# Attention over 1024 tokens in fp32: another order of the set-up, a fold of the last denominators by a small product, and the last additions on two engines

## The chip, the cores and the metric

The kernel runs on one core of one Trainium2 chip. The metric is the device time of one execution in microseconds; lower is better. The kernel before takes 1792.73 us, the median of 3 runs (1791.67 to 1793.33). The engines of the core are TensorE (PE in the profile, with PEld for its weight loads), VectorE (DVE), ScalarE (ACT), GpSimd (POOL) and SyncE (SP), which issues the large transfers.

## The reference

For 32 images x of 256 channels and 32 x 32 pixels, an attention over the 1024 pixels of each image, and a skip connection. All of it is in float32.

```
qkv = einsum('oc,bchw->bohw', w_in, x) + b_in        # w_in 768 x 256
q, k, v = split(qkv, 3)
scores = einsum('bchw,bcHW->bhwHW', q, k) / sqrt(256)
attn = softmax(scores over the 1024 keys)
h = einsum('bhwHW,bcHW->bchw', attn, v)
out = einsum('oc,bchw->bohw', w_out, h) + b_out + x
```

## The kernel before, in words

**Weights folded once.** The set-up turns the weights into two products: `at` = Wk-transposed by Wq, so that the scores of an image are x-transposed by g with g = `at` applied to x, and `wv` = Wv and Wout multiplied, so that the values come out already projected. Small one-column products make the bias terms: `gq` (added to g), `cqk` and the extra column of `wv` (the score bias of each key, `sk`), and `fb` (the output's bias, added to x as the residual). These products are float32; on TensorE each appears as two instructions in the profile. The loads stand in SP's queue in the order `wout`, the q and k part of `win` (512 KB), the first image (two halves), the v part of `win` (256 KB), the second image; the biases go through ACT's queue.

**Split numbers.** Everything in the image loop is a pair of a rounded part `hi` and a rest `lo`, and each product is three passes (lo by hi, hi by lo, hi by hi). ACT makes `hi`, and VectorE or POOL makes `lo` by a subtraction.

**One image.** An image b is worked in two halves j of 512 queries. TensorE makes 12 projections into a ring of four PSUM banks (`project`, L622 in `product`), 8 score tiles of 128 keys by 512 queries for each half (`scores`, also L622), and the value products (`values`, L668) into two banks `pv`. ACT moves scores into `s`; VectorE keeps a running maximum over the key tiles in the PSUM bank `mx` (`max_step_of`, L434 and L438), brings it to all partitions (`maximum_everywhere`), and subtracts it (`subtract_max`, L495); ACT takes the exponential (L362) and rounds it to `e_hi` (L369); POOL subtracts to get `e_lo` (`split_p`, L258), and sums the exponentials over the key tiles into `dsum` (`sum_chunk`, L265; `sum_pair`, L271). VectorE makes of `dsum` a denominator for each query: a transpose by 32 x 32 blocks and a reduction (`quad_sum`, L469 and L471), three copies between quarters of the partitions and four small reductions (`gather_sum`, L477 and L480), a reciprocal (`invert`, L485), and a transpose of a broadcast (`spread_rden`, L490). It scales the output (`scale_output`, L522), and POOL adds the residual (`add_residual`, L277). The order on each engine is written out by hand, and every engine executes its queue in order. TensorE's order is: scores of half 0, values of the last image's half 1, scores of half 1, values of half 0, projections of the next image.

**The set-up on TensorE.** After four transposes of `wout` (L686) the order is: `gq` columns and the key-bias column, the `cqk` column, the `fb` columns, then `at` into `ring[1]`, then `wv` into `ring[2]` and `ring[3]` (all at L677 in `weights`). VectorE takes each out of PSUM in that order (L528 to L545).

**The end.** For the last image's last half there is no next image to hide behind. ACT takes the exponential and rounds chunk by chunk; VectorE splits P itself (L501, its own `split_p`) between the steps of `divide` for half 0; then it goes through `divide` for half 1, whose values stand in `ring`, and adds the residual in two pieces (L601). One store of 512 KB ends the kernel. POOL sums both halves and adds the residual of half 0.

Of the kernel before, what the change touches and what calls it, by code (L numbers as in the profile page):

```python
# [31 lines left out]
def attention_program(nc, x, w_in, b_in, w_out, b_out, out):  # L32
# [65 lines left out]
    w_in_v = w_in.rearrange("(t p) c -> p t c", p=P)  # L98
    w_out_v = w_out.rearrange("(t p) c -> p t c", p=P)
    b_in_v = b_in.rearrange("(t p) -> p t", p=P)  # L100
    b_out_v = b_out.rearrange("(t p) -> p t", p=P)

    with ExitStack() as ctx:
# [15 lines left out]
        ones = sb("ones", [P, P])  # L119

# [35 lines left out]
        w_cols = mx[:, 0:2 * CB + 1]  # L156
# [13 lines left out]
        w_cols_full = sem("w_cols_full")  # L170
        w_cols_ready = sem("w_cols_ready")
# [24 lines left out]
        e_lo_tail = sem("e_lo_tail")  # L196
# [18 lines left out]
        def _(sp):  # L215
# [12 lines left out]
            sp.dma_start(win[:, 0:2 * CB, :], w_in_v[:, 0:2 * CB, :]).then_inc(qk_loaded, 16)  # L228
            load(0)
            sp.dma_start(win[:, 2 * CB:, :], w_in_v[:, 2 * CB:, :]).then_inc(wv_loaded, 16)  # L230
# [10 lines left out]
            for b in (B - 2, B - 1):  # L241
                for j in range(HALVES):
                    store(b, j)
            for j in range(HALVES):
                sp.wait_ge(out_stored[j], 16 * B)

        @block.gpsimd
        def _(pool):
# [6 lines left out]
            def split_p(h, j, c):  # L255
                part = slice(CHUNK * c, CHUNK * (c + 1))
                pool.wait_ge(e_hi, CHUNKS * h + c + 1)
                nc.gpsimd.tensor_tensor(e["lo"][:, part, :], s[j][:, part, :], e["hi"][:, part, :].bitcast(F32),  # L258
                                        ALU.subtract).then_inc(e_lo, 1)
# [30 lines left out]
            def batch(b, par, first=False, last=False):  # L290
# [15 lines left out]
                if not last:  # L306
                    for c in range(CHUNKS):
                        split_p(h + 1, 1, c)
                for c in range(1, CHUNKS):
                    sum_chunk(h + 1, 1, c)  # L310
                sum_pair(h + 1)
# [6 lines left out]
            add_residual(B - 1, 0, 1)  # L318

        @block.scalar  # L320
        def _(act):
# [57 lines left out]
            for dst, src in ((bin_, b_in_v), (bout, b_out_v)):  # L379
                act.dma_start(dst[:], src, allow_slow_non_contiguous=True).then_inc(b_loaded, 16)  # L380
# [5 lines left out]
            act.wait_ge(w_cols_ready, 3)  # L386
# [40 lines left out]
        def _(dve):  # L427
# [44 lines left out]

            def gather_sum(h):
# [24 lines left out]
            def split_p(h, j, c):  # L498
                part = slice(CHUNK * c, CHUNK * (c + 1))
                dve.wait_ge(e_hi, CHUNKS * h + c + 1)  # L500
                nc.vector.tensor_tensor(e["lo"][:, part, :], s[j][:, part, :], e["hi"][:, part, :].bitcast(F32),  # L501
                                        ALU.subtract).then_inc(e_lo_tail, 1)

# [20 lines left out]


            at_ps = ring[1][:].rearrange("p (t c) -> p t c", t=CB)
            dve.wait_ge(b_loaded, 16 * 2)
            nc.vector.tensor_tensor(bqbk[:], bin_[:, 0:CB], bin_[:, CB:2 * CB], ALU.mult).then_inc(bqbk_ready, 1)  # L528
            dve.wait_ge(wout_t_full, 1)
            nc.vector.tensor_copy(wout_t[:], ring[0][:].rearrange("p (t c) -> p t c", t=CB)).then_inc(wout_t_ready, 1)  # L530
            dve.wait_ge(w_cols_full, 1)
            nc.vector.tensor_copy(gq[:], w_cols[:, 0:CB]).then_inc(w_cols_ready, 1)
            nc.vector.tensor_copy(cqk[:], w_cols[:, 2 * CB:2 * CB + 1]).then_inc(w_cols_ready, 1)
            nc.vector.tensor_tensor(fb[:], w_cols[:, CB:2 * CB], bout[:], ALU.add).then_inc(w_cols_ready, 1)
# [3 lines left out]
            nc.vector.tensor_tensor(at["lo"][:], at_ps, at["hi"][:].bitcast(F32), ALU.subtract).then_inc(at_ready, 1)  # L538
            dve.wait_ge(wv_full, 1)
# [7 lines left out]
            dve.wait_ge(w_cols_ready, 3)  # L547
            for t in range(PROJ):
                split_proj(0, 0, t)

# [20 lines left out]
            def batch(b, par, first=False, last=False):  # L571
# [15 lines left out]
                if last:  # L587
                    for c in range(CHUNKS - 1):
                        subtract_max(h + 1, 1, c)
                    split_p(h + 1, 1, 0)  # L590
                    subtract_max(h + 1, 1, CHUNKS - 1)
                    for c in range(1, CHUNKS):
# [5 lines left out]
                    dve.wait_ge(o_ready, HALVES * B - 1)  # L598
                    for ob in range(CB):
                        dve.wait_ge(o_scaled, CB * (h + 1) + ob + 1)  # L600
                        add = nc.vector.tensor_tensor(o[1][:, ob, :], o[1][:, ob, :], res[par][:, ob, QH:], ALU.add)  # L601
                    add.then_inc(o_ready, 1)
# [14 lines left out]
        def _(pe):  # L617
# [36 lines left out]
            def values(b, j, par, banks=pv, tail=False):  # L654

                h = HALVES * b + j
                for kt in range(KT):
                    if kt % CHUNK == 0:
                        c = kt // CHUNK
                        if tail:  # L660
                            pe.wait_ge(e_lo_tail, c + 1)
                        else:
                            pe.wait_ge(e_lo, CHUNKS * h + c + 1)
                    for ob in range(CB):
                        if kt == 0 and banks is pv:
                            wait(pe, o_scaled, CB * (h - 1) + ob + 1)
                        for i, (a, m_) in enumerate(PASSES):
                            last = nc.tensor.matmul(banks[ob][:], v[par][a][:, kt, ob * P:(ob + 1) * P], e[m_][:, kt, :],  # L668
# [87 lines left out]
```

## Time and profile before

| | |
|---|---|
| runs (us) | 1791.67, 1793.33, 1792.73; median 1792.73 |
| the profiled execution (us) | 1792.51, of which the span is 1790.7 |
| TensorE busy | 1772.2 us, 8496 matmul instructions |
| VectorE, ScalarE, GpSimd busy | 1383.2, 1175.2 and 1441.6 us |
| first product that uses `win` | at 7.37 us |
| first projection | at 19.41 us |
| first value product of the last half | at 1769.23 us |
| end of the last addition | 1787.43 us |

Busy time is the sum of an engine's instructions; the span runs from the first to the last event of the execution. In a timeline each row is an instruction or a merged run of equal ones: start, time from the first one's start to the last one's end, engine, line, operation, output, inputs and shapes, and count. Matmuls overlap, so that the pitch of a run is the distance between the starts of its neighbours.

### The profile page before, as it was taken

How to read it: one execution, taken by the hardware profiler on the slowest of the kernel's cores; microseconds unless marked ns; L12 is line 12 of the kernel's file. 1: busy time of each engine (PE TensorE's matmuls, PEld its weight loads, DVE VectorE, ACT ScalarE, POOL GpSimd, SP SyncE). 2: the span in 40 equal slices, each digit the busy share in tenths (PEclk: the TensorE clock that was granted, in tenths of full speed). 3: DMA queues.
4: the chain of work that ended last, by engine and by line, in shares of the span. 5: the costliest groups of instructions: out<-in, count | busy, mean ns of one | idle time of the engine just before them, and what ended most of it. 6: DMA issues, size and time to landing. Idle time of an engine off the chain costs nothing.

```text
span 1790.7 us, 27846 instructions
## 1 busy us (share of the span) xinstructions
PE 1772.2 (99%) x8496; PEld 1494.6 (83%) x8496; DVE 1383.2 (77%) x2577; ACT 1175.2 (66%) x1793; POOL 1441.6 (81%) x644
## 2 busy tenths in 40 slices
PE   8999999999999999999999999999999999999997
PEld 7788888888888888888888888888888888888886
DVE  3778777788777787777887777877778877778778
ACT  4776666665767666666667576676666666766764
POOL 1888779877789777798777897777977778877787
PEclk9999999999999999999999999999999999999999
DMA  2011110111110110101111101101011110011000
GB/s 71 1 48 48 47 35 23 35 47 47 35 47 12 47 47 35 47 15 44 47 47 35 39 19 47 47 35 47 12 47 47 47 35 27 31 47 47 35 24 36
DMA packets 36961, 68.38 MB, mean 38 GB/s; under 512 B 3152, under 2 KB 4176, under 8 KB 36944
## 3 DMA queue, kind: packets, MB, share of 16 engines
q1 hardware_dynamic: 35888, 68.17, 10.8%
q8 instruction: 9, 0.15, 0.0%
q10 hardware_dynamic: 1056, 0.00, 0.0%
q14 instruction: 8, 0.07, 0.0%
HBM read 34.61 MB, written 33.55 MB: 38 GB/s over the span
## 4 chain that ended last, share of the span: by engine, by line
PE 96%; DVE 2%; POOL 1%; ACT 1%; issue 0%; DMA 0%; DVEq 0%; SPq 0%
PE ring L622 58%; PE pv L668 37%; POOL e_lo L258 1%; PE ring L677 0%; DVE e_lo L501 0%; DMA win<-in_L_conv_w_in 0%; DVE s L495 0%; PE mx L677 0%; ACT g_hi L341 0%; POOL x_lo L252 0%; POOL dsum L265 0%; ACT e_hi L369 0%; ACT s L362 0%; DVE m L457 0%; DVE den L480 0%
## 5 line engine op out<-in xcount | busy, mean ns | idle before, releaser
L258 POOL TENSOR_TENSOR e_lo<-s,e_hi 128x1024 fp32r<-128x1024 f32 x252 | 598.9, 2415 | 311.7 <-ACT e_hi L369 311.7
L355 ACT ACTIVATE s<-ring,sk 128x512 f32<-128x512 f32 x512 | 352.0, 688 | 261.1 <-PE ring L622 259.6
L362 ACT ACTIVATE s<-s 128x1024 f32<-128x1024 f32 x256 | 271.4, 1060 | 254.5 <-DVE s L495 250.2
L668 PE MATMUL pv<-e_hi,v_lo 128*128 128x512 f32 x1008 | 392.2, 389 | 1.4 <-POOL e_lo L258 1.4
L668 PE MATMUL pv<-e_hi,v_hi 128*128 128x512 f32 x1008 | 392.1, 389 | 0.0
L668 PE MATMUL pv<-e_lo,v_hi 128*128 128x512 f32 x1008 | 392.1, 389 | 0.0
L438 DVE TENSOR_TENSOR mx<-mx,s 128x512 f32<-128x512 f32 x384 | 268.3, 699 | 111.5 <-ACT s L355 106.2
L265 POOL TENSOR_TENSOR dsum<-dsum,s 128x1024 f32<-128x1024 f32 x128 | 310.3, 2424 | 13.9
L622 PE MATMUL ring<-x_hi,g_lo 128*128 128x512 f32 x1024 | 315.8, 390 | 0.0
L622 PE MATMUL ring<-x_lo,g_hi 128*128 128x512 f32 x1024 | 315.5, 389 | 0.0
L622 PE MATMUL ring<-x_hi,g_hi 128*128 128x512 f32 x1024 | 315.4, 389 | 0.0
L495 DVE TENSOR_TENSOR s<-s,mb 128x1024 f32<-128x1024 f32 x256 | 295.7, 1216 | 2.2
L369 ACT CAST e_hi<-s 128x1024 fp32r<-128x1024 f32 x256 | 266.8, 1042 | 0.1
L622 PEld LDWEIGHTS ring<-x_lo,g_hi 128*128 128x128 f32 x1024 | 192.2, 188 | 40.3
L622 PEld LDWEIGHTS ring<-x_hi,g_hi 128*128 128x128 f32 x1024 | 192.2, 188 | 40.1
L668 PEld LDWEIGHTS pv<-e_hi,v_lo 128*128 128x128 f32 x1008 | 189.2, 188 | 41.1 <-POOL e_lo L258 1.8
L509 DVE SCALAR_TENSOR_TENSOR g_lo<-ring,gq,g_hi 128x512 fp32r<-128x512 f32 x128 | 96.1, 751 | 164.3 <-ACT g_hi L341 164.3
L668 PEld LDWEIGHTS pv<-e_hi,v_hi 128*128 128x128 f32 x1008 | 189.2, 188 | 39.3
L668 PEld LDWEIGHTS pv<-e_lo,v_hi 128*128 128x128 f32 x1008 | 189.2, 188 | 39.2
L622 PEld LDWEIGHTS ring<-x_hi,g_lo 128*128 128x128 f32 x1024 | 190.1, 188 | 37.9 <-DVE v_lo L513 0.3
L252 POOL TENSOR_TENSOR x_lo<-raw,x_hi 128x1024 fp32r<-128x1024 f32 x64 | 152.3, 2403 | 8.2 <-ACT x_hi L327 8.2
L265 POOL TENSOR_TENSOR dsum<-s 128x1024 f32<-128x1024 f32 x64 | 154.6, 2416 | 1.1 <-ACT s L362 1.1
(75 smaller groups left out, 2361.5 us busy)
## 6 DMA issues: line engine op xcount, KB each, us to landing
raw<-in_x SPq DMA_DIRECT2D x64, 512.0 KB, 4.5
out<-o SPq DMA_DIRECT2D x64, 512.0 KB, 2.8
win<-in_L_conv_w_in SPq DMA_DIRECT2D x1, 512.0 KB, 6.1
wout<-in_L_conv_w_out SPq DMA_DIRECT2D x1, 256.0 KB, 3.1
win<-in_L_conv_w_in SPq DMA_DIRECT2D x1, 256.0 KB, 7.7
bin<-in_L_conv_b_in ACTq DMA_DIRECT2D x1, 3.0 KB, 4.0
bout<-in_L_conv_b_out ACTq DMA_DIRECT2D x1, 1.0 KB, 5.9
```

The source lines that it names most:

```text
L252: nc.gpsimd.tensor_tensor(xs["lo"][:, :, part], raw[:, :, part], xs["hi"][:, :, part].bitcast(F32), ALU.subtract).then_inc(x_lo, 1)
L258: nc.gpsimd.tensor_tensor(e["lo"][:, part, :], s[j][:, part, :], e["hi"][:, part, :].bitcast(F32), ALU.subtract).then_inc(e_lo, 1)
L265: nc.gpsimd.tensor_tensor(dsum2[:], a, s[j][:, CHUNK * c:CHUNK * (c + 1), :], ALU.add).then_inc(sum_step, 1)
L355: nc.scalar.activation(s[j][:, kt, :], ring[kt % RING][:], ACT.Identity, bias=sk[:, kt:kt + 1]).then_inc(scores_out, 1)
L362: nc.scalar.activation(s[j][:, part, :], s[j][:, part, :], ACT.Exp, scale=SCALE).then_inc(exp_done, 1)
L369: nc.scalar.copy(e["hi"][:, part, :], s[j][:, part, :]).then_inc(e_hi, 1)
L438: nc.vector.tensor_tensor(mx[:], mx[:], s[j][:, kt, :], ALU.max).then_inc(max_step, 1)
L495: nc.vector.tensor_tensor(part, part, mb[:].unsqueeze(1).broadcast_to([P, CHUNK, QH]), ALU.subtract).then_inc(sub_done, 1)
L509: nc.vector.scalar_tensor_tensor(out=g["lo"][:, i, part], in0=ring[t % RING][:], scalar=gq[:, i:i + 1], in1=g["hi"][:, i, part].bitcast(F3 ...
L622: last = nc.tensor.matmul(dst, stationary(a, cb), moving(m_, cb), start=(i == 0), stop=(i == len(steps) - 1))
L668: last = nc.tensor.matmul(banks[ob][:], v[par][a][:, kt, ob * P:(ob + 1) * P], e[m_][:, kt, :], start=(kt == 0 and i == 0), stop=(kt == KT ...
```

## The change

The rows of `w_in` and `b_in` are dealt to the partitions in pairs of neighbours instead of 128 apart, and the transposes of `wout` read every second column to match. In the set-up `at` comes first on TensorE, then `gq` and `cqk`, the key-bias columns, `wv`, and last the `fb` columns, which get a place of their own in the bank `mb` and semaphores of their own. In the last half of the last image POOL makes all of `e_lo`, the first chunk tile by tile; VectorE sums the exponentials over the key tiles in `mx` (`tail_sum_step`), and the denominators are folded over the four quarters of the partitions by a product with a constant matrix `fold`. The last value products are ordered so that output block 0 is finished ahead of block 1; POOL adds the residual to block 0 and VectorE to block 1, and each is stored by a transfer of its own.

```diff
-    w_in_v = w_in.rearrange("(t p) c -> p t c", p=P)
+    w_in_v = w_in.rearrange("(n p t) c -> p n t c", p=P, t=CB)
...
-        w_cols = mx[:, 0:2 * CB + 1]
+        w_cols = mx[:, 0:CB + 1]
+        f_cols = mb[:, 0:CB]
...
-            sp.dma_start(win[:, 0:2 * CB, :], w_in_v[:, 0:2 * CB, :]).then_inc(qk_loaded, 16)
+            sp.dma_start(win[:, 0:2 * CB, :].rearrange("p (n t) c -> p n t c", t=CB),
+                         w_in_v[:, 0:2]).then_inc(qk_loaded, 16)
...
+            store(B - 1, 0)
+            for ob, added in enumerate((first_added, o_tail)):
+                sp.wait_ge(added, 1)
+                sp.dma_start(out_v[B - 1, :, ob, QH:], o[1][:, ob, :]).then_inc(out_stored[1], 16)
...
-                if not last:
+                if last:
+                    for kt in range(CHUNK):
+                        split_p_tile(h + 1, 1, kt)
+                    for c in range(1, CHUNKS):
+                        split_p(h + 1, 1, c)
...
+            pool.wait_ge(o_scaled, CB * HALVES * B - 1)
+            nc.gpsimd.tensor_tensor(o[1][:, 0, :], o[1][:, 0, :], res[1][:, 0, QH:], ALU.add).then_inc(first_added, 1)
...
+            def tail_sum_step(h, kt):
+                dve.wait_ge(exp_done, CHUNKS * h + kt // CHUNK + 1)
+                if kt == 1:
+                    nc.vector.reduce_sum(mx[:], s[1][:, 0:2, :].rearrange("p k q -> p q k"),
+                                         AX.X).then_inc(sum_tail, 1)
+                else:
+                    dve.wait_ge(sum_tail, kt - 1)
+                    nc.vector.tensor_tensor(mx[:], mx[:], s[1][:, kt, :], ALU.add).then_inc(sum_tail, 1)
+            def tail_quads(h, total):
+                nc.vector.transpose(dsum_t[:], total).then_inc(dsum_turned, 1)
+                dve.wait_ge(dsum_turned, h + 1)
+                nc.vector.reduce_sum(qs[:], dsum_t[:], AX.X).then_inc(qsum_ready, 1)
+            def tail_invert(h, j):
+                dve.wait_ge(den_full, j + 1)
+                nc.vector.reciprocal(r[:], ring[2 + j][:, 0:QB]).then_inc(r_ready, 1)
...
+            nc.vector.reduce_sum(fold[:], ident[:].rearrange("p (a i) -> p i a", a=QUADS).unsqueeze(1).broadcast_to(
+                [P, QUADS, SQ, QUADS]), AX.X).then_inc(fold_ready, 1)
...
                 if last:
-                    for c in range(CHUNKS - 1):
+                    for c in range(CHUNKS):
                         subtract_max(h + 1, 1, c)
-                    split_p(h + 1, 1, 0)
-                    subtract_max(h + 1, 1, CHUNKS - 1)
-                    for c in range(1, CHUNKS):
-                        split_p(h + 1, 1, c)
-                        divide(b, 0, [c - 1])
-                    divide(b, 0, range(CHUNKS - 1, DIVIDE))
-                    divide(b, 1, range(DIVIDE), ring)
...
+                    dve.wait_ge(sum_step, SUMS * (h + 1))
+                    tail_quads(h, dsum[:])
+                    for kt in range(1, CHUNK * 2):
+                        tail_sum_step(h + 1, kt)
+                    tail_invert(h, 0)
+                    divide(b, 0, range(3, DIVIDE))
+                    for kt in range(CHUNK * 2, KT):
+                        tail_sum_step(h + 1, kt)
+                    dve.wait_ge(sum_tail, KT - 1)
+                    tail_quads(h + 1, mx[:])
+                    tail_invert(h + 1, 1)
+                    spread_rden(h + 1)
                     for ob in range(CB):
+                        finish_tail(b, par, ob)
+                    add_last(b, par)
...
+                def denominators(j):
+                    pe.wait_ge(qsum_ready, HALVES * b + j + 1)
+                    nc.tensor.matmul(ring[2 + j][:, 0:QB], fold[:].rearrange("p a i -> p (a i)"), qs[:],
+                                     start=True, stop=True).then_inc(den_full, 1)
+                for kt in range(KT - CHUNK):
+                    pe.wait_ge(e_lo, CHUNKS * (HALVES * b + 1) + (kt + 1 if kt < CHUNK else kt // CHUNK + 2))
+                    for ob in range(CB):
+                        last = pair(kt, ob)
...
+                    if kt == CHUNK - 1:
+                        denominators(0)
+                pe.wait_ge(e_lo, CHUNKS * (HALVES * b + 2) + 1)
+                for ob in range(CB):
+                    for kt in range(KT - CHUNK, KT):
+                        last = pair(kt, ob)
+                    last.then_inc(pv_tail, 1)
+                    if ob == 0:
+                        denominators(1)
...
-                                               wout[:, ob, t * P:(t + 1) * P], ident[:])
+                                               wout[:, ob, t:C:CB], ident[:])
...
+            pe.wait_ge(b_loaded, 16 * 2)
+            for c in range(CB):
+                weights(w_cols[:, c:c + 1], lambda t: wq(t, c), bk)
+            pe.wait_ge(bqbk_ready, 1)
+            weights(w_cols[:, CB:CB + 1], lambda t: ones[:], lambda t: bqbk[:, t:t + 1]).then_inc(w_cols_full, 1)
+            for c in range(CB):
+                weights(ring[2 + c][:, C:C + 1], lambda t: wk(t, c), bq)
...
+            for c in range(CB):
+                last = weights(f_cols[:, c:c + 1], lambda t: wout_t[:, t, c * P:(c + 1) * P], bv)
+            last.then_inc(f_cols_full, 1)
...
```

## Rows read from the trace of the kernel before

**Rows 1.** The page, busy time (us), share of the span and instructions:
```profile
PE 1772.2 (99%) x8496; PEld 1494.6 (83%) x8496; DVE 1383.2 (77%) x2577; ACT 1175.2 (66%) x1793; POOL 1441.6 (81%) x644
```

**Rows 2.** The chain of waits at both ends: start us, us, what.
```profile
1.25 6.08 DMA win<-in_L_conv_w_in
...
1736.75 10.88 PE pv L668 x48
...
1786.83 0.60 DVEq L103
```

**Rows 3.** Timeline of TensorE in the set-up, 3.5 to 20.5 us:
```profile
3.87 1.11 PE L686 MATMUL ring<-ident,wout 128*128 128x128 f32 x4 [3.87 <-DMA wout<-in_L_conv_w_out]
7.37 1.01 PE L677 MATMUL mx<-bin,win 128*128 128x1 f32 x4 [2.38 <-DMA win<-in_L_conv_w_in]
...
13.36 3.76 PE L677 MATMUL ring<-win 128*128 128x256 f32 x8
16.92 2.85 PE L677 MATMUL ring<-wout_t,win 128*128 128x256 f32 x8
19.41 0.81 PE L622 MATMUL ring<-x_hi,at_lo 128*128 128x512 f32 x2
```

**Rows 4.** Stretches of the set-up (clock, DMA share, GB/s last), then a DMA issue:
```profile
4.50:5.00 0.50, 0.48 (x3) 0.08 (x1) 0.00 (x0) 0.00 (x0) 0.00 (x0) 1.00 0.74 222
7.00:7.50 0.50, 0.13 (x1) 0.13 (x1) 0.34 (x2) 0.00 (x0) 0.00 (x0) 1.00 1.05 410
17.00:18.00 1.00, 1.00 (x4) 0.82 (x3) 0.80 (x2) 0.00 (x0) 0.00 (x0) 1.00 0.00 0
...
win<-in_L_conv_w_in SPq DMA_DIRECT2D x1, 512.0 KB, 6.1
```

**Rows 5.** Timeline of GpSimd in the set-up:
```profile
9.66 4.67 POOL L252 TENSOR_TENSOR x_lo<-raw,x_hi 128x1024 fp32r<-128x1024 f32 x2 [8.18 <-ACT x_hi L327]
```

**Rows 6.** Timeline of VectorE in the last image, 1735 to 1791 us:
```profile
1752.03 1.26 DVE L434 TENSOR_REDUCE mx<-s 128x512 f32<-128x1024 f32 x1
1753.39 1.50 DVE L438 TENSOR_TENSOR mx<-mx,s 128x512 f32<-128x512 f32 x2
...
1763.87 3.48 DVE L495 TENSOR_TENSOR s<-s,mb 128x1024 f32<-128x1024 f32 x3
1767.30 1.23 DVE L501 TENSOR_TENSOR e_lo<-s,e_hi 128x1024 fp32r<-128x1024 f32 x1
...
1769.58 2.31 DVE L501 TENSOR_TENSOR e_lo<-s,e_hi 128x1024 fp32r<-128x1024 f32 x1
...
1780.77 0.70 DVE L469 STREAM_TRANSPOSE dsum_t<-dsum 128x512 f32<-128x512 f32 x1
1781.51 0.69 DVE L471 TENSOR_REDUCE mb<-dsum_t 128x16 f32<-128x512 f32 x1
...
1783.86 0.25 DVE L485 RECIPROCAL r<-den 128x16 f32<-128x16 f32 x1
1784.14 0.71 DVE L490 STREAM_TRANSPOSE rb<-r 128x512 f32<-128x512 f32 x1
1784.94 1.29 DVE L522 TENSOR_TENSOR o<-ring,rb 128x512 f32<-128x512 f32 x2
1786.15 1.28 DVE L601 TENSOR_TENSOR o<-o,res 128x512 f32<-128x512 f32 x2
```

**Rows 7.** Timeline of GpSimd in the last image:
```profile
1746.57 9.49 POOL L258 TENSOR_TENSOR e_lo<-s,e_hi 128x1024 fp32r<-128x1024 f32 x4 [8.94 <-ACT e_hi L369]
...
1765.94 1.30 POOL L271 TENSOR_TENSOR dsum<-dsum 128x512 f32<-128x512 f32 x1
...
1770.95 6.54 POOL L265 TENSOR_TENSOR dsum<-dsum,s 128x1024 f32<-128x1024 f32 x2
```

**Rows 8.** Timelines of ScalarE and TensorE in the last half:
```profile
1766.21 1.06 ACT L369 CAST e_hi<-s 128x1024 fp32r<-128x1024 f32 x1
...
1769.23 0.39 PE L668 MATMUL ring<-e_hi,v_lo 128*128 128x512 f32 x1
```

More of the change, by code:

```diff
@@ L119, in attention_program @@
         ones = sb("ones", [P, P])
+        fold = sb("fold", [P, QUADS, SQ])
+        qs = sb("qs", [P, QB])
         wout_t = sb("wout_t", [P, CB, C])
@@ L195, in attention_program @@
         e_lo = sem("e_lo")
[L196 removed]
+        fold_ready = sem("fold_ready")
+        den_full = sem("den_full")
+        first_added = sem("first_added")
+        pv_tail = sem("pv_tail")
+        sum_tail = sem("sum_tail")
+        o_tail = sem("o_tail")
         pv_done = sem("pv_done")
@@ L652, in project, with values_tail, pair, values @@
                 last.then_inc(ring_full, 1)
-            def values(b, j, par, banks=pv, tail=False):
+            def values_tail(b, par):
+                def pair(kt, ob):
+                    for i, (a, m_) in enumerate(PASSES):
+                        last = nc.tensor.matmul(ring[ob][:], v[par][a][:, kt, ob * P:(ob + 1) * P], e[m_][:, kt, :],
+                                                start=(kt == 0 and i == 0),
+                                                stop=(kt == KT - 1 and i == len(PASSES) - 1))
+                    return last
+                def denominators(j):
+                    pe.wait_ge(qsum_ready, HALVES * b + j + 1)
+                    nc.tensor.matmul(ring[2 + j][:, 0:QB], fold[:].rearrange("p a i -> p (a i)"), qs[:],
+                                     start=True, stop=True).then_inc(den_full, 1)
+                pe.wait_ge(fold_ready, 1)
+                for kt in range(KT - CHUNK):
+                    pe.wait_ge(e_lo, CHUNKS * (HALVES * b + 1) + (kt + 1 if kt < CHUNK else kt // CHUNK + 2))
+                    for ob in range(CB):
+                        last = pair(kt, ob)
+                    if kt % CHUNK == CHUNK - 1:
+                        last.then_inc(pv_done, 1)
+                    if kt == CHUNK - 1:
[7 more added lines that the diff above has]
+                        denominators(1)
+            def values(b, j, par):
                 h = HALVES * b + j
@@ L659, in values @@
                         c = kt // CHUNK
[L660 to L663, printed above, removed]
+                        pe.wait_ge(e_lo, CHUNKS * h + c + 1)
                     for ob in range(CB):
-                        if kt == 0 and banks is pv:
+                        if kt == 0:
                             wait(pe, o_scaled, CB * (h - 1) + ob + 1)
                         for i, (a, m_) in enumerate(PASSES):
-                            last = nc.tensor.matmul(banks[ob][:], v[par][a][:, kt, ob * P:(ob + 1) * P], e[m_][:, kt, :],
+                            last = nc.tensor.matmul(pv[ob][:], v[par][a][:, kt, ob * P:(ob + 1) * P], e[m_][:, kt, :],
                                                     start=(kt == 0 and i == 0),
@@ L733, in _ @@
             pe.wait_ge(scores_out, SCORES * B)
-            values(B - 1, 1, 1, ring, tail=True)
+            values_tail(B - 1, 1)
 INPUTS = ["x", "L0_conv_w_in", "L0_conv_b_in", "L0_conv_w_out", "L0_conv_b_out"]
```

78 lines of the change are left out of this document (42 added, 36 removed).

## The prediction

> **What bounds the kernel now.** I read the page's busy shares first: TensorE is busy 1772.2 of 1790.7 us [rows 1], so time can be won only where its stream starts, where it ends, and after its last product. The chain of waits shows those ends: it starts with 6.08 us of the load of `win` [rows 2], then is TensorE's, with a block of 48 value products taking 10.88 us (0.2267 us each), and it ends on VectorE, whose last addition ends at 1787.43 [rows 2]. I then opened the timeline by engine at both ends [rows 3, 5 to 8].
>
> The head: `win` lands, and the first product from it starts at 7.37. Up to 13.36 there are 28 instructions with a one-column operand (0.214 us each), then 16 with 256 columns, then the first projection at 19.41 [rows 3]. The first eight wide ones take 16.92 − 13.36 = 3.56 us, the next eight only 19.41 − 16.92 = 2.49 us. The same instruction halving its pitch is the clock's step from 1.2 to 2.4 GHz, though the granted-clock column reads 1.00 over all of the set-up [rows 4]: the level is read from the pitch. If the slow pitch is 0.445 and the fast one half of it, the 1.07 us saved are 4.8 fast instructions, so the clock rose near 18.3: about 5.0 us after the first wide product, and after six microseconds of one-column products that left it slow.
>
> The tail: the last values product waits for VectorE, which carries the last splits of P, two whole folds of denominators, four scalings and two additions one after the other, while POOL sums beside it.
>
> **The change: the loads.** `w_in` and `b_in` are cut so that two rows lie side by side in a partition. If the transfer joins the two rows, the 512 KB of `win` go as 2 KB pieces rather than 1 KB, and the bias as half as many. While the 1 KB pieces go, the queues move 222 GB/s; with the 2 KB pieces of `x`, 410 GB/s [rows 4]. 524 kB take 2.4 us at the first rate and 1.3 at the second, an estimate of 1.1 us saved, with the bias pieces perhaps 1.4 of the 6.1 us to landing [rows 4]. Bounds: 0 (rows not joined) and 2.0. I take 1.4: first wide product at 6.0. The transposes of `wout` now read every second column; they take 1.11 us from 3.87 [rows 3], and at twice that would end by 6.1, a loss of 0.1 at most.
>
> **The set-up's order.** The instructions on TensorE are the same 44, in the order 8 wide (`at`), 20 one-column, 8 wide (`wv`), 8 one-column (`f_cols`). At the slow pitch that is 3.56 + 20 × 0.214 + 3.56 + 8 × 0.214 = 13.1 us; at the fast pitch half of it. Nothing else comes last in it: `at` is turned into hi and lo on VectorE beside the one-column products; x_lo is ready from 12.0 (half of 4.67 us from 9.66 [rows 5]) and earlier if `x` lands earlier; `fb` is now off the way, needed only by the residual. So the head is set by the load and by when the clock rises, and there are three cases:
> - (a) it rises at about the end of the first wide block: 3.56 + 9.55 / 2 = 8.3, with 0.3 for lateness 8.6; projections start at 14.6 instead of 19.4: 4.8 us won (4.0 to 5.8).
> - (b) it rises in the second wide block or in the last narrow one: 13.1 less about 1.0, start at 18.1: 1.3 won (0.5 to 1.8).
> - (c) the 20 narrow products break the run and the clock rises only among the projections: start at 19.1, and then 1 to 5 us of 512-column products at half pace, which lose 0.5 to 2.5: −1.2 (−2.2 to −0.2).
>
> After that TensorE is busy to 1769, so a head shift goes through whole.
>
> **The tail.** Up to the subtractions nothing moves. The splits of the last half go from VectorE to POOL. POOL is free at 1767.24 and the first rounded chunk is there at 1767.27 [rows 7, 8]. Two split tiles of 512 at 1.30 (the row of a 512-wide addition) and three chunks at 2.37 (four in 9.49) [rows 7] end at 1777.0. TensorE enters this half at 1769.23 [rows 8], when the first tile has been ready for 0.6 us. Eight pairs of 1.36 us follow: chunk 1 at 1772.2 (POOL's end), chunk 2 at 1774.9, the last two tiles of output block 0 from 1777.6 to 1779.0.
>
> VectorE, from its row at 1763.87: four subtractions at 1.16 (4.64), transpose and reduction for half 0 (0.70 + 0.69 with gaps 1.45), first sum 1.26 [rows 6], two more sums (1.50 for two), reciprocal 0.25, spread 0.71, two scalings 1.29 (these three with gaps 2.4), four sums (2.9), transpose and reduction (1.45): 15.6, that is 1779.5. The fold over partitions for half 0 is on TensorE behind tile 1, done near 1772.4, and VectorE asks for it at 1772.7: no wait. The second fold is behind block 0 (1779.0), so TensorE waits 0.5 us for VectorE, with the six products of block 1 queued behind it: they end at 1781.3. VectorE: fold and its way through PSUM 0.45 (nothing here shows it; the least is one short product, 0.1, the most a 512-column one with its 0.39 us of latency twice, 0.8), reciprocal and spread 1.0, scaling 0.65 to 1781.65, again to 1782.3, addition 0.68 to 1783.0. Block 1 needs no wait. POOL adds block 0 beside it: 1781.7 + 1.30 = 1783.0; half 0's own addition ran long before, behind the split, and its store no longer stands close to the end.
>
> The splits of P on VectorE took 1.23 us and, beside POOL's sums, 2.31, and those sums 3.27 instead of about 2.4 [rows 6, 7]. Both final additions read two SBUF tensors at the same moment, so I add 0.3: 1783.3. The Trainium skill (SBUF — State Buffer, "Who interferes with whom") says that of a VectorE instruction with two SBUF inputs and a GpSimd one that reads SBUF the later waits for the earlier to finish. The rows show part of that, since each side grew by about 1 us; by the rule alone VectorE's addition would start at 1783.0 and end at 1783.7, 0.4 later than mine.
>
> From the last addition to the end of the span were 1790.7 − 1787.43 = 3.27 us for 512 KB. Now two transfers of 256 KB follow each other; the bytes of the last take half as long, but it can wait for the first one's issue. I take 3.1 (2.6 to 3.6), giving 1786.4: 4.3 won, with 3.4 to 5.0 as the bounds. `fold` is one reduction of 512 elements (0.69, the row of `dsum_t`) laid into VectorE's wait for the first scores: nothing; without that cover 0.7.
>
> **The sum.** The profiled execution took 1792.51, 0.2 under the median of the runs. 1792.51 − 4.8 − 4.3 = 1783.4, or 1783.6 against the median.
>
> **Rivals.** (a) is the forecast. For it: wide products are what preceded the rise, and they now come first. Against it: the rise came 5.0 us after they began, and the first block is only 3.56 long. One execution doesn't tell how the clock takes an interrupted run. (b) 1792.6 − 1.3 − 4.3 = 1787.0 (1786 to 1788.5): the second block does it; for it speaks that the clock then has wide work before and behind the narrow. (c) 1792.6 + 1.2 − 4.3 = 1789.5 (1788 to 1791): for it speaks that 6 us of narrow products left the clock slow. The Trainium skill (TensorE: Matmul & The Clock Gate, "What's actually happening") has the slow clock as the resting state and sustained activity as what releases it; it speaks for (b) or (c), as the new order interrupts the wide run. The trace agrees so far that the narrow ones released nothing.
> (d) The other side, one mechanism: the interruption keeps the clock at 1.2 GHz far into the first batch. Each microsecond of that costs 0.5; with the 4.3 of the tail and 0.3 of the start against it, it loses from 9.2 us on, and is slower by over 3.6 us from about 16 us, for instance 20 us: 1792.6 − 4.6 + 10 = 1798. Against it: dense 512-column products do nothing else than hold the fast clock everywhere later (0.2267 us pitch).
> (e) The rows of `w_in` are not joined: every case 1.4 later, (a) 1785.0.
>
> **Chances.** (a) 0.48 with (e) in it at a tenth, (b) 0.20, (c) 0.27, (d) 0.05. 0.2% is 3.6 us and about what this kernel's measurement tells from no change (its runs span 1.7). Faster by more than that, below 1789.1: all of (a) and (b) and a quarter of (c): 0.74. Same: most of (c), some of (d): 0.22. Slower: 0.04. (a) alone is 1781.5 to 1785.5; the range, reaching over (b) and most of (c), is 1781.8 to 1790.0.
>
> **What would show it.** Loads: the first wide product at about 6.0 in TensorE's timeline; 7.4 would be (e). Clock: the pitch of the second wide block, 0.22 in (a), 0.43 at its start in (b) and (c); the first projection's start at 14.6, 18.1 or 19.1, and projections at 0.23 or 0.45 us. Tail, counted from the first value product of the last half: POOL's last split ends 7.8 after it, VectorE's last sum 8.8 after, the last addition 14.1 after it instead of 18.2; VectorE must show no wait for the first fold. The forecast is wrong if VectorE waits in the tail for POOL or TensorE, if POOL's splits run at 3.2 us, or if the first batch loses to a later wait what the head won.

## The result, and the profile after

The changed kernel takes 1789.2 us, the median of 20 runs (1784.79 to 1791.25); the kernel before takes 1792.17 (1791.17 to 1793.96, leaving out one of its 20 runs, which took 4085.18). The ratio is 0.9983 (0.9976 to 0.999): 3.0 us faster, where 9.1 were forecast. The time lies inside the range and the direction is right, but the forecast's case is not the likeliest one.

The 20 runs don't scatter, they fall into three groups: 3 at 1784.8 to 1785.1, 8 at 1787.5 to 1789.2, and 9 at 1790.8 to 1791.3. The profiled execution, 1785.06, is one of the three fastest, so its head looks as forecast:

```profile
5.99 3.78 PE L767 MATMUL ring<-win 128*128 128x256 f32 x8 [1.00 <-DMA win<-in_L_conv_w_in]
9.57 1.35 PE L767 MATMUL mx<-bin,win 128*128 128x1 f32 x8
10.78 0.58 PE L767 MATMUL mx<-bqbk,ones 128*128 128x1 f32 x4
11.23 1.03 PE L767 MATMUL ring<-bin,win 128*128 128x1 f32 x8
12.12 1.97 PE L767 MATMUL ring<-wout_t,win 128*128 128x256 f32 x8
13.93 0.95 PE L767 MATMUL mb<-bin,wout_t 128*128 128x1 f32 x8
14.74 0.70 PE L684 MATMUL ring<-x_hi,at_lo 128*128 128x512 f32 x2
```

That is TensorE's timeline of the set-up, to be read against [rows 3]. The first wide block runs at the slow pitch (3.58 us from its start to the next row), the second at the fast one (12.12 to 13.93). The clock rose in between: the first eight one-column products take 1.21 us to the next row, the later eight only 0.81 to 0.9. The first projection is at 14.74 instead of 19.41: 4.67 us won.

The tail, by the timelines of VectorE and GpSimd in the last image, answering [rows 6, 7]:

```profile
1769.57 0.25 DVE L518 RECIPROCAL r<-ring 128x16 f32<-128x16 f32 x1
...
1771.86 3.10 DVE L508 TENSOR_TENSOR mx<-mx,s 128x512 f32<-128x512 f32 x4
...
1775.75 0.69 DVE L514 TENSOR_REDUCE qs<-dsum_t 128x16 f32<-128x512 f32 x1
1776.92 0.26 DVE L518 RECIPROCAL r<-ring 128x16 f32<-128x16 f32 x1 [0.49 <-PE ring L727]
...
1778.02 1.29 DVE L571 TENSOR_TENSOR o<-ring,rb 128x512 f32<-128x512 f32 x2
1779.41 1.19 DVE L577 TENSOR_TENSOR o<-o,res 128x512 f32<-128x512 f32 x1
```
```profile
1764.40 2.56 POOL L278 TENSOR_TENSOR e_lo<-s,e_hi 128x512 fp32r<-128x512 f32 x2
1766.91 7.12 POOL L273 TENSOR_TENSOR e_lo<-s,e_hi 128x1024 fp32r<-128x1024 f32 x3
...
1778.79 1.26 POOL L345 TENSOR_TENSOR o<-o,res 128x512 f32<-128x512 f32 x1 [2.40 <-DVE o L571]
```

The last half's first value product starts at 1766.28 here. Counted from it, the last addition ends after 14.32 us (1780.60) and the span after 16.97 (1783.25); before these were 18.20 and 21.47. The tail won 4.5.

4.67 and 4.5 make 9.2, but the span fell by only 7.4. The rest was lost where no edit was expected to act: from the first projection to the last half's first value product before took 1749.82 us (19.41 to 1769.23), after takes 1751.54 (14.74 to 1766.28), 1.72 more. The loss recurs in every second image, after half 1's last running maximum on VectorE. The same instruction in the timelines of before and of after, in the second iteration of the loop over pairs of images:

```profile
277.06 0.70 DVE L438 TENSOR_TENSOR mx<-mx,s 128x512 f32<-128x512 f32 x1 [0.67 <-ACT s L355]
```
```profile
272.78 0.70 DVE L465 TENSOR_TENSOR mx<-mx,s 128x512 f32<-128x512 f32 x1 [0.78 <-ACT s L382]
```

It starts 0.11 us later behind the same eviction. From the maximum the delay passes through the subtraction, the exponential and `g` to TensorE, where two rows of projections start 0.38 us apart (287.16 and 287.54) that start 0.27 apart in before (291.56 and 291.83). In the loop's first iteration the delay is larger, and the chain of waits shows what VectorE did with it (start, us, what):

```profile
162.34 0.03 issue
162.37 0.04 DVEq L464
162.41 0.40 issue
162.81 0.71 DVE mx L465
```

The eviction is done at 162.34, VectorE's sequencer has passed its wait at 162.41, and the engine starts 0.40 us after that with nothing in the profile to wait for. There ScalarE waits 4.45 us for the subtraction where it waited 4.08 before, and the same two rows of projections start 0.64 us apart instead of 0.26: TensorE loses 0.4 us. With the loop's 15 iterations that is 0.4 + 14 × 0.11 = 1.9, close to the 1.72 lost.

### The profile page after: what moved, and what is told of

It is laid out like the page before. It is cut to its first block, busy times and chain, and to the rows that moved or that the text cites. A ratio compares the mean times of both kernels' runs of the same rounds, so it can differ in the third digit from the quotient of the medians.

```text
span 1783.3 us, 27848 instructions
## 1 busy us (share of the span) xinstructions
PE 1770.6 (99%) x8500; PEld 1492.2 (84%) x8500; DVE 1379.0 (77%) x2566; ACT 1176.3 (66%) x1793; POOL 1441.4 (81%) x646
## 2 busy tenths in 40 slices
DMA packets 36209, 68.38 MB, mean 38 GB/s; under 512 B 2784, under 2 KB 3040, under 8 KB 36192
## 3 DMA queue, kind: packets, MB, share of 16 engines
q1 hardware_dynamic: 35520, 68.17, 10.9%
## 4 chain that ended last, share of the span: by engine, by line
PE 96%; DVE 1%; POOL 1%; ACT 1%; issue 1%; DMA 0%; SPq 0%; ACTq 0%; DVEq 0%
PE ring L684 58%; PE pv L758 37%; POOL e_lo L273 1%; PE ring L720 0%; PE ring L767 0%; DMA win<-in_L_conv_w_in 0%; ACT e_hi L396 0%; ACT g_hi L368 0%; ACT s L389 0%; DVE s L542 0%; POOL e_lo L278 0%; DVE m L484 0%; POOL x_lo L267 0%; POOL dsum L285 0%; DVE mb L490 0%
## 5 line engine op out<-in xcount | busy, mean ns | idle before, releaser
L273 POOL TENSOR_TENSOR e_lo<-s,e_hi 128x1024 fp32r<-128x1024 f32 x255 | 605.8, 2410 | 309.2 <-ACT e_hi L396 309.2
L285 POOL TENSOR_TENSOR dsum<-dsum,s 128x1024 f32<-128x1024 f32 x126 | 304.0, 2413 | 13.6
```

What stands on the lines that cost most here:

```text
L285: nc.gpsimd.tensor_tensor(dsum2[:], a, s[j][:, CHUNK * c:CHUNK * (c + 1), :], ALU.add).then_inc(sum_step, 1)
```

## The experiments

The theory behind them (T1 where an expectation gives it a number): the tail gains 4.4 in every run; 1.7 of it is lost again by the late maximum, which comes from where the loop's instructions lie on VectorE after one more instruction ahead of it; and the head gains 4.7, 1 or −1 by where TensorE's clock rises. The rivals: the tail's gain differs from run to run (the two last additions, the fold's product), or the middle is lost to a real resource, such as TensorE, the loads or PSUM banks.

**1 and 2: the halves of the change.** `e1_tail_only` has before's loads and set-up order with the new tail and `fold`; `e2_head_only` has the new loads and order with before's tail and without `fold`. Of each, some lines of its diff against the changed kernel:

```diff
-    w_in_v = w_in.rearrange("(n p t) c -> p n t c", p=P, t=CB)
+    w_in_v = w_in.rearrange("(t p) c -> p t c", p=P)
```
```diff
-            nc.vector.reduce_sum(fold[:], ident[:].rearrange("p (a i) -> p i a", a=QUADS).unsqueeze(1).broadcast_to(
-                [P, QUADS, SQ, QUADS]), AX.X).then_inc(fold_ready, 1)
...
-            values_tail(B - 1, 1)
+            values(B - 1, 1, 1, ring, tail=True)
```

> The loads and the set-up's order of the kernel before, with the new tail. Theory 1 (the executions of the changed kernel differ by where TensorE's clock rises in the set-up, and the tail's gain is the same in each): about 4.4 us under the kernel before, 1787.8, or up to 1789.7 if the 1.9 us that the changed kernel loses between the first image and the last belong to the tail's code; all executions within about 2 us of each other, as those of the kernel before. Theory 2 (the tail's gain comes and goes, the head's is steady): a spread of 6 us, as in the changed kernel, and a median near 1792 less 0 to 4.

> The new loads and the new order of the set-up, with the tail of the kernel before. Theory 1: the spread of 6 us is here: clusters near 1792.2 - 4.8, - 1.3 and + 1.2 (each up to 1.9 later if the loss in the middle comes with the head); which one is seen in the profile is told by the pitch of the second wide block, 0.22 us or 0.43. Theory 2: 1787.5, all executions within 2 us.

Measured: e1 1789.41 us (1788.48 to 1790.14, 11 runs), ratio 0.9986 (0.9977 to 0.9995); e2 1790.82 (1787.63 to 1793.42, 11 runs), ratio 0.9993 (0.9984 to 1.0002), which by itself is not told from no change. The spread belongs to the head: 1.7 us in e1, 5.8 in e2. The runs of e2 lie at 1787.6 (one), 1790.1 to 1791.7 (seven) and 1792.9 to 1793.4 (three), near the three times expected, with the early rise again the rarest. The tail's end is 16.97 us after the last half's first value product in e1 as in the whole change, and the middle of e1 is 1751.58: the loss comes with the tail edit. In e2, without `fold`, the late maximum is gone; in its profiled execution, the slowest of the eleven, the middle took 1751.18 only because the first projections ran at the slow pitch (18.96 to about 22).

**3: the wide products side by side.** The 16 wide ones first, the 28 narrow ones behind.

```diff
+            pe.wait_ge(wout_t_ready, 1)
+            pe.wait_ge(wv_loaded, 16)
+            for c in range(CB):
+                last = weights(ring[2 + c][:, 0:C], lambda t: wv_in(t, c), lambda t: wout_t[:, t, :])
             pe.wait_ge(b_loaded, 16 * 2)
...
-            pe.wait_ge(wout_t_ready, 1)
-            pe.wait_ge(wv_loaded, 16)
-            for c in range(CB):
-                last = weights(ring[2 + c][:, 0:C], lambda t: wv_in(t, c), lambda t: wout_t[:, t, :])
```

> The changed kernel with both wide blocks of the set-up side by side and all 28 one-column products behind them. Theory 1: nothing interrupts the wide run of 7.1 us at the slow pitch, so the clock rises about 5.0 us after its start, as in the kernel before, in every execution; 11 wide ones at 0.445, five at 0.22, 28 narrow ones at 0.107, with 0.5 us of waiting for the v part of win: projections start near 15.3 and the time is near 1785.7, executions within 2 us. Rival (the clock doesn't mind the interruption, the spread is from something else): a spread of 6 us and the changed kernel's median of 1789.

Measured: 1785.52 us, ratio 0.9969 (0.9957 to 0.9981): four runs at 1785.15 to 1785.6, but two at 1788.96 and 1789.23. Four runs meet the expected 1785.7, so with the wide products together the early rise is the usual one, as far as the times tell; that all runs would lie together was wrong. The only profiled run is one of the two slow ones; the timeline of TensorE, and then its set-up by stretches (columns: stretch, length, busy time of PE, PEld, DVE, ACT, POOL with counts, granted clock, DMA share, GB/s):

```profile
9.83 2.77 PE L767 MATMUL ring<-wout_t,win 128*128 128x256 f32 x8 [0.32 <-DMA win<-in_L_conv_w_in]
12.43 0.95 PE L767 MATMUL ring<-bin,win 128*128 128x1 f32 x8
...
14.58 1.59 PE L767 MATMUL mb<-bin,wout_t 128*128 128x1 f32 x8
16.03 1.20 PE L684 MATMUL ring<-x_hi,at_lo 128*128 128x512 f32 x2
```
```profile
14.00:15.00 1.00, 1.00 (x11) 1.00 (x10) 0.98 (x5) 0.00 (x0) 0.00 (x0) 0.94 0.00 0
15.00:15.50 0.50, 0.50 (x4) 0.50 (x4) 0.00 (x0) 0.00 (x0) 0.00 (x0) 0.50 0.00 0
...
20.00:21.00 1.00, 1.00 (x4) 0.79 (x3) 0.51 (x1) 0.00 (x0) 0.00 (x0) 0.50 0.00 0
21.00:22.00 1.00, 1.00 (x7) 0.90 (x6) 0.00 (x0) 0.46 (x1) 0.00 (x0) 0.65 0.00 0
22.00:23.00 1.00, 1.00 (x11) 1.00 (x10) 0.74 (x2) 0.75 (x3) 0.00 (x0) 1.00 0.00 0
```

The clock rose in the second wide block (2.60 us for eight, neither 3.56 nor 1.81), and fell again at about 15 us, inside the one-column products, although TensorE was busy without a gap (1.00 of 1.00). The projections from 16.03 to 21.3 ran at 1.2 GHz, which makes the middle 1754.14, some 2.6 more than with the late maximum alone.

**4: the clock raised before the loads land.** TensorE is idle while `wout` and `win` travel. Eight 512-column products on a constant tile are laid into those waits, six ahead of the transposes and two behind, with one `memset` on VectorE.

```diff
+            nc.vector.memset(warm[:].bitcast(F32), 1.0).then_inc(warm_ready, 1)
...
+            def warm_up(n):
+                for _ in range(n):
+                    nc.tensor.matmul(ring[3][:], warm[:, 0:P], warm[:], start=True, stop=True)
+            pe.wait_ge(warm_ready, 1)
+            warm_up(6)
...
             last.then_inc(wout_t_full, 1)
+            warm_up(2)
```

> The changed kernel with 8 products of 512 columns on a constant tile, whose results nobody reads, laid into TensorE's wait for its loads (six ahead of the transposes, two ahead of the first wide block). Theory 1: wide work then stands ahead of the narrow ones for long enough, the clock rises in the first wide block or sooner, and the 13.1 us of the set-up shrink to between 6.6 and 8.5: projections start between 12.6 and 14.7, the time is 1783 to 1785 in every execution. Rival (spread from something else): the changed kernel's 1784.8 to 1791.3 again.

Measured: 1781.31 us (1780.93 to 1783.33, 5 runs), ratio 0.9943 (0.993 to 0.9957). This beats both kernels: 7.9 us under the changed one, 10.9 under the one before. Four of the five runs lie at 1780.9 to 1781.4, under the expected range; the fifth, at 1783.33, has no profile. TensorE's timeline, then the maximum that was late:

```profile
1.46 2.93 PE L777 MATMUL ring<-warm 128*128 128x512 f32 x6 [1.46 <-DVE warm L584]
...
6.08 1.99 PE L770 MATMUL ring<-win 128*128 128x256 f32 x8 [0.20 <-DMA win<-in_L_conv_w_in]
...
12.68 0.71 PE L687 MATMUL ring<-x_hi,at_lo 128*128 128x512 f32 x2
```
```profile
270.16 0.70 DVE L467 TENSOR_TENSOR mx<-mx,s 128x512 f32<-128x512 f32 x1 [0.67 <-ACT s L384]
```

The first wide block now runs at the fast pitch from its start, and the projections begin 2.06 us earlier than in the profiled execution of the changed kernel, which is one of its fastest. The late maximum is gone too (0.67 again, the middle 1749.81): the `memset` had moved the loop by one more instruction. These two, 2.06 and 1.73 us, are the whole distance from that execution (1785.06 to 1781.31). So about 1.7 of the 7.9 us come from the maximum, which this edit was not meant to mend, and the rest from the clock.

**5: one more instruction on VectorE, nothing else.** e1 with a `memset` of one column ahead of everything.

```diff
+            nc.vector.memset(pad[:], 1.0)
```

> The kernel with the tail alone (set-up and loads of the kernel before), and one more instruction on VectorE in the set-up: a memset of a 128x1 tile that nobody reads. It only moves VectorE's later instructions by one place. Theory (the 1.75 us between the first projection and the last half that the changed kernel and the tail alone lose, 1751.5 against 1749.8 us, are a stall of VectorE's instruction supply at one place of the loop, ahead of the last running maximum, which the added reduction for fold has moved onto the path): the stretch is 1749.8 again and the time 1787.6, against 1789.4 for the tail alone. Rival (they belong to the data flow of the new tail or to fold's work): 1789.4.

Measured: 1787.81 us (1786.83 to 1788.94, 11 runs), ratio 0.9976 (0.9967 to 0.9985), 1.6 us better than e1 with an instruction more; the middle is 1750.12, and the maximum is on time:

```profile
275.68 0.70 DVE L463 TENSOR_TENSOR mx<-mx,s 128x512 f32<-128x512 f32 x1 [0.67 <-ACT s L380]
```

So the loss is no price of `fold`'s work (in e10 a `memset` alone brings it), and it is not lost to TensorE, the loads or PSUM, which are the same in e1 and e5. Counting the instructions added on VectorE ahead of the loop over all kernels here: none (before, e2, e6), no late maximum; one (after, e1, e3, e7, e8, e10), late; two (e4, e5), not late. In the loop's second iteration the maximum starts 0.12 us after the eviction with none, 0.23 or 0.24 with one, 0.13 with two. The dependence on the number of instructions ahead is shown; that it is the supply of instructions to VectorE is argued from the 0.40 us of "issue" above.

**6: the loads alone, in before's order.**

```diff
-    w_in_v = w_in.rearrange("(t p) c -> p t c", p=P)
+    w_in_v = w_in.rearrange("(n p t) c -> p n t c", p=P, t=CB)
```

> The kernel before with the new loads alone: rows of w_in and b_in in pairs, transposes of wout to match; old order, old tail. Theory: the first product from win starts 1.2 to 1.4 us earlier and nothing else changes, so the time is 1790.9 (1790.4 to 1791.4), executions as close as those of the kernel before. Rival (the loads win nothing, as the clock then rises later in the set-up's work): 1792.2.

Measured: 1791.25 us (11 runs) beside 1792.02, ratio 0.9995 (0.9986 to 1.0004): 0.8 us, inside the range given for the time, but less than the 1.2 to 1.4 expected and not clear of noise. The timeline of TensorE says part of why:

```profile
6.65 0.99 PE L679 MATMUL mx<-bin,win 128*128 128x1 f32 x4 [1.58 <-DMA bout<-in_L_conv_b_out]
```

In before's order the first products need the biases, which now come last (`win` lands at 6.32, `bout` at 6.51). So the first product starts 0.72 us earlier than in before's trace, and some 0.2 more stay unused; only the new order, whose first products need `win` alone, can use the whole of the earlier landing.

**7 and 8: the parts of the tail.** e7 is e1 with both last additions on VectorE; e8 is e1 with before's fold over partition quarters on VectorE (three copies and four reductions for each half) in place of the product.

```diff
-            nc.gpsimd.tensor_tensor(o[1][:, 0, :], o[1][:, 0, :], res[1][:, 0, QH:], ALU.add).then_inc(first_added, 1)
...
+                        add_last(b, par, ob)
```
```diff
-                nc.vector.reduce_sum(qs[:], dsum_t[:], AX.X).then_inc(qsum_ready, 1)
+                nc.vector.reduce_sum(quads[:, 0, :], dsum_t[:], AX.X).then_inc(qsum_ready, 1)
+                gather_sum(h)
```

> The tail alone with both last additions on VectorE: scale block 0, add block 0, scale block 1, add block 1; POOL adds nothing at the end. In the changed kernel VectorE's own addition took 1.19 us beside POOL's, against 0.68 alone. Theory (the two additions don't run beside each other): the last addition ends 14.3 us after the last half's first value product, as with two engines, since four operations of 0.65 take 2.6 from 11.75; the first store starts 0.7 earlier; time 1789.4, or 0.3 less. Rival (two engines do save): 14.9, 1790.0.

> The tail alone, with both folds over the quarters of the partitions back on VectorE (three copies and four small reductions each) instead of the product with fold. Theory (VectorE's chain is what ends the tail): each old fold costs 1.65 us there; the second one replaces a round trip over TensorE of 0.5: 2.8 us slower than the tail alone, 1792.2. Rival (half 0's fold is hidden, only the last one counts): 1.2 slower, 1790.6.

Measured: e7 1789.52 us (ratio 0.9987, 0.9978 to 0.9996), e8 1792.15 (ratio 1.0, 0.9991 to 1.0009). VectorE's last rows in e7 and in e8:

```profile
1783.03 0.69 DVE L572 TENSOR_TENSOR o<-o,res 128x512 f32<-128x512 f32 x1
...
1784.43 0.69 DVE L572 TENSOR_TENSOR o<-o,res 128x512 f32<-128x512 f32 x1
```
```profile
1782.77 0.60 DVE L521 COPY mb<-mb 32x16 f32<-32x16 f32 x3
1783.40 0.95 DVE L524 TENSOR_REDUCE den<-mb 32x16 f32<-32x64 f32 x4
1784.39 0.25 DVE L529 RECIPROCAL r<-den 128x16 f32<-128x16 f32 x1
```

The fold by a product is worth 2.9 of the tail's gain: with the old fold the last addition ends 17.22 us after the first value product instead of 14.32. From the reduction's end (1782.73) to the reciprocal (1784.39) the copies and small reductions take 1.66 where the product takes 0.48, and those of half 0 (1.5) stand in VectorE's way ahead of it. The two engines for the additions are worth little: one after the other on VectorE each takes 0.69, the last one ends 14.64 after the first value product instead of 14.32, between the 14.3 of the theory and the 14.9 of its rival, and the end is 17.14 after instead of 16.97, with medians 0.1 apart.

**9, 11 and 12: the changed kernel again.** No edit; three more executions under the profiler, since only the fastest group had been seen.

> The changed kernel as it is, for a profile of another execution. Its profiled execution was one of the three fastest of twenty. Theory: an execution near 1789 or 1791 us shows the clock rising later (second wide block at a pitch of 0.43 us, first projections at 0.43), with the same 17.0 us from the last half's first value product to the end and the same 1.7 us lost in the middle. Rival (the slow executions lose in the tail or in the middle): the set-up as in the first profile, projections at 14.7.

> The changed kernel, unaltered, one execution more, to see where TensorE's clock rises in an execution of the middle group of its times (1787.5 to 1789.2). Theory: the three groups are the three places of the rise, each 1.7 us above the forecast's own time for it because of VectorE's late maximum. An execution of 1788.5 to 1789.2 then starts its projections at 17.5 to 18.5 and runs them at the fast pitch (0.23 us), with the second wide block at the slow pitch at least at its start. Rival: the middle group is the early rise followed by a fall of the clock among the narrow products, as in the run with both wide blocks side by side: projections start at 14.6 to 16 and run at 0.43 us for some microseconds. An execution of another group shows the start at 14.7 (1785) or 19.1 (1791) again and tells nothing between the two.

> The same as the run before it, once more, since about half of the executions fall in the middle group: projections from 17.5 to 18.5 at the fast pitch if the clock rises late once, from 14.6 to 16 at the slow pitch if it rises early and falls back.

Measured: e9 1788.88 us (8 runs, 1785.48 to 1791.13; ratio 0.9982, 0.9971 to 0.9992), its profiled execution 1791.13; e11 1791.16; e12 1789.09. TensorE's timeline in e9, then in e12:

```profile
14.05 3.76 PE L767 MATMUL ring<-wout_t,win 128*128 128x256 f32 x8
17.61 1.71 PE L767 MATMUL mb<-bin,wout_t 128*128 128x1 f32 x8
19.17 1.20 PE L684 MATMUL ring<-x_hi,at_lo 128*128 128x512 f32 x2
...
21.88 0.77 PE L684 MATMUL ring<-x_hi,at_lo 128*128 128x512 f32 x2
22.49 0.62 PE L684 MATMUL ring<-x_lo,at_hi 128*128 128x512 f32 x2
```
```profile
14.07 3.76 PE L767 MATMUL ring<-wout_t,win 128*128 128x256 f32 x8
17.62 1.11 PE L767 MATMUL mb<-bin,wout_t 128*128 128x1 f32 x8
18.59 0.70 PE L684 MATMUL ring<-x_hi,at_lo 128*128 128x512 f32 x2
```

In e9, of the slowest group, the second wide block and the first six or seven projection products run at the slow pitch, and the fast one comes at about 22 us; e11 is the same (projections from 19.04, the rise a little later). In e12, of the middle group, the clock rises in the last narrow block (eight in 0.97 us to the next row instead of 1.56), and the projections start at 18.59 at the fast pitch. The rival, an early rise with a fall behind it as in e3, is out for e12. With e9's eight runs and these two, the 30 executions of the changed kernel are 4 of the fast group, 14 of the middle and 12 of the slow.

**10: before with the raised clock.** The kernel before with eleven wide products on a constant tile in the same two waits.

```diff
+            warm_up(6)
...
+            warm_up(5)
```

> The kernel before with nothing changed but 11 products of 512 columns on a constant tile (six ahead of the transposes, five behind them), whose results nobody reads, and a memset for the tile. Theory (the price of the set-up is the slow clock, not its order): the 12.0 us from the first product of win to the first projection become 6.6 to 7.5, and the projections wait for x_lo no earlier than 12.0: they start near 14; time 1792.1 - 5.3 = 1786.8 (1786 to 1788.5). Rival (the order of the new set-up is what wins): no more than 1 us under the kernel before.

Measured: 1791.6 us (10 runs, at 1790.0 to 1790.2 and 1791.6 to 1792.2), ratio 0.9997 (0.9987 to 1.0006). The expected gain of five is missing. The profiled execution, 1789.97, is one of the four faster ones; of the six slower no profile exists. TensorE's set-up by stretches and its timeline:

```profile
9.50:10.00 0.50, 0.50 (x6) 0.50 (x6) 0.00 (x0) 0.50 (x1) 0.50 (x1) 0.86 0.04 14
10.00:10.50 0.50, 0.50 (x3) 0.50 (x4) 0.09 (x2) 0.48 (x1) 0.50 (x1) 0.50 0.00 0
```
```profile
9.16 1.22 PE L680 MATMUL mx<-bin,wout_t 128*128 128x1 f32 x8
10.24 3.46 PE L680 MATMUL ring<-win 128*128 128x256 f32 x8
13.54 1.89 PE L680 MATMUL ring<-wout_t,win 128*128 128x256 f32 x8
```

The clock was up when the one-column products began at 6.90, and fell at about 9.9, while TensorE was busy with them; the first wide block (3.30 us to the next row) then ran slow nearly to its end. Of the 4.2 us that the head still won in this execution (first projection at 15.21), the late maximum took 1.7, from the one instruction added on VectorE. With the changed order (e4) the raised clock held; that it held because wide products stand between the narrow ones is argued, not shown.

## Why the prediction was wrong

**Where it failed, first: the choice of (a).** The forecast gave 0.48 to a rise at the end of the first wide block. It is one execution in seven or eight (4 of 30). (b) had 0.20 and is the most frequent with 14, (c) had 0.27 and is 12. The sizes of the cases were right: projections from 14.6, 18.1 and 19.1 forecast, 14.74, 18.59 and 19.17 measured, and in (c) 1.6 us lost to slow projections, inside the 0.5 to 2.5 given. The argument against (a) stood in the prediction: the clock of the kernel before rose 5.0 us after its first wide product, and the first block is 3.58 long. That figure was itself of one execution: in before's order the second wide block takes 2.49 us to the next row in before, 2.75 in e8, 1.84 in e7 and 1.68 in e5, so the rise differs there as well, only at little cost. What the prediction lacked was that one program has several places of the rise; it treated as one unknown what is a lottery in each execution. What decides the place in an execution, no run here shows. The Trainium skill (TensorE: Matmul & The Clock Gate, "What's actually happening") says that the count of slow products at the start of one kernel differs from run to run; the three starts of the projections above agree.

**Second: "a head shift goes through whole".** It lost 1.7 us between the first projection and the last half, in all cases alike. The place of the failure is `fold`'s reduction, costed at nothing because VectorE waits there. It took 1.11 us instead of the forecast 0.69 and is indeed hidden, as VectorE waits another 1.79 behind it; but as one instruction more ahead of the loop it made the maximum late in 15 iterations (experiment 5).

With these two the groups can be added up from the forecast's own times: (a) 1783.6 + 1.7 = 1785.3 (measured 1784.8 to 1785.5), (b) 1787.0 + 1.7 = 1788.7 (measured 1787.5 to 1789.2), (c) 1789.5 + 1.7 = 1791.2 (measured 1790.7 to 1791.3). The median falls into (b).

**Loads: the time right, the reason not.** `win` lands 4.7 us after its issue instead of 6.1 [rows 4], and 3040 packets are under 2 KB instead of 4176, so the rows were joined and (e) falls:

```profile
DMA packets 36209, 68.38 MB, mean 38 GB/s; under 512 B 2784, under 2 KB 3040, under 8 KB 36192
win<-in_L_conv_w_in SPq DMA_DIRECT2D x1, 512.0 KB, 4.7
```

The first wide product at 5.99 is the forecast 6.0, but that was partly luck: the other profiles of the changed kernel have it at 6.22 to 6.37, and with the old loads (before, e1, e5, e7, e8) the first product from `win` starts at 6.75 to 7.37, so about 0.8 us is usual where 1.4 was forecast. Most of the 1.4 was to come from a higher rate of the joined pieces, and the stretches don't show one: the half microsecond that reads 222 GB/s in [rows 4] reads 172 after. They differ earlier. First before, then two stretches of after:

```profile
3.00:3.50 0.50, 0.00 (x0) 0.00 (x0) 0.00 (x0) 0.16 (x1) 0.00 (x0) 1.00 0.87 61
```
```profile
3.00:3.50 0.50, 0.00 (x0) 0.00 (x0) 0.00 (x0) 0.10 (x1) 0.00 (x0) 1.00 1.19 308
...
4.50:5.00 0.50, 0.49 (x3) 0.09 (x1) 0.00 (x0) 0.00 (x0) 0.00 (x0) 1.00 0.61 172
```

The packets under 512 B, among them the bias's, fell from 3152 to 2784; that fewer of these small pieces freed the early stretch is likely, but no run changed the bias alone.

**The tail: 4.5 for 4.3, in the steps forecast, with two small misses that partly cancel** (the last addition 0.2 later, what follows it 0.45 shorter). POOL's last split ends 7.75 after the first value product (7.8 forecast), VectorE's last sum 8.7 (8.8), the last addition 14.32 (14.1). VectorE waits for no first fold; for the second it waits 0.49, from the reduction's end to the reciprocal's start 0.48 (0.45 forecast, between 0.1 and 0.8). From the last addition to the span's end 2.65 (3.1 forecast): the last store is not held up by the first. Too small was the price of the two additions beside each other, 0.3 forecast. VectorE's addition takes 1.19 where it takes 0.69 alone (e7), 0.5 more, and its end is 0.55 behind POOL's, which ends at 1780.05. The rule of the Trainium skill that the prediction weighed (SBUF — State Buffer, "Who interferes with whom") had the later one wait for the earlier; by it VectorE's addition would end one plain 0.69 behind POOL's end, at 1780.74, and it ended at 1780.60. With the forecast's 0.3 it would have ended at 1780.40, so the measured end lies between the two, a little nearer the rule.

**(d), the slow outcome,** did not occur: the latest rise seen is at about 22.5 us (e11).

## What to carry to other kernels

A gain that hangs on when TensorE's clock rises is a gain in some executions only: fill the waits for the first loads with wide products on any constant tile, and keep long stretches of one-column products out of the set-up; with the changed order that turned 3 us into 10.9, 1.7 of it from the maximum that was on time again. After any edit ahead of a loop compare the loop's own length between the traces, even where the edit's work is hidden, and try one instruction more or less on the engine that is late. For a fold over partitions at an exposed end a product with a constant matrix beats copies and reductions between partition quarters, here 0.48 us for 1.66.

## What the runs showed of the hardware that was not expected

- TensorE's granted clock fell to 0.50 while the engine was busy without a gap, on one-column products: at about 9.9 us in e10, after 3 us of them, and at about 15 in e3, after 2.5.
- The rise to 2.4 GHz came at about 10, 18 or 22 us in executions of one program, which by itself spreads the time over 6 us. Before any fall the granted-clock column reads 1.00 at either pitch; only the pitch tells the level.
- One instruction more on VectorE ahead of a loop cost 1.7 us over 15 iterations, and a second one gave back 1.5 to 1.7.
